# Flamingo block, first cross-attention group as two pairs: a new order of the start on every engine

## The diff under test

Group 0 of the cross-attention is cut into two parts of two batch elements each, so there are five parts (2, 2, 4, 4, 4), and the tensors' slices, semaphore values and bank waits go by part. Parts 1 and 2 have banks of their own for several stages. Each engine gets a straight program `first_parts` for the start, and the step pipeline now begins at n = -5 on TensorE, ScalarE and VectorE (-3 on GpSimd), with the remaining stages of parts 2 and 3 placed by hand in steps -5 to -1. The 24 small bias products (L540) go from step -2 into the start, after part 0's `mixed`, into another bank; the two products of the centred w1 for layer 1 go from the start into step -5, while those for layer 0 stay in the start. The load of the first layer's wqkv is issued ahead of the second half of x and ctx. GpSimd builds the rotary tables after part 0's context. Beside the first 12, the start has 16 unread matmuls in place of 20, at other places. VectorE's first `h_scaled` moves from step 5, behind `attn_residual` and `inverse`, to the end of step 4, ahead of `stack_in`; later groups keep their step. ScalarE's `norm_out` stands earlier in its step.

```diff
--- before.py
+++ after.py
...
+        PART = [(0, 0, 2), (0, 2, 2), (1, 0, GB), (2, 0, GB), (3, 0, GB)]
+        UPTO = [2, 4, 8, 12, 16]
+
         def x_at(n, early):
 
             g, left = divmod(n + early, GB)
-            return g if left == 0 and 0 <= g < NG else None
+            return g + 1 if left == 0 and 2 <= g < NG else None
+
+        def items(p):
+            g, a, k = PART[p]
+            return range(a, a + k)
+
+        def batches(t, p):
+            g, a, k = PART[p]
+            return t[:, g * GB + a:g * GB + a + k, :]
+
+        def slots(t, p):
+            g, a, k = PART[p]
+            return t[:, a:a + k]
+
+        def bank_of(stage, p):
+
+            if stage in ("context_T", "values"):
+                return {1: KB, 2: TQ}.get(p, FB)
+            if stage in ("probs_T", "out_T"):
+                return KB if (stage, p) == ("probs_T", 1) else FB
+            if stage == "mixed":
+                return OB if p <= 2 else FB
+            if p in (1, 2):
+                return (QB, SB)[p - 1]
+            return OB if p < 2 or (stage == "scores" and p == 3) else FB
+
+        def part_of(stage, p, parts=128, width=128):
+            g, a, k = PART[p]
+            return ps[0:parts, bank_of(stage, p), a * 128:(a + k) * 128].rearrange("p (b n) -> p b n", b=k)[:, :, 0:width]
...
+            sp.dma_start(wqkv_raw[:, 0, :], wqkv[:, 0, :]).then_inc(ld_wqkv[0], 16)
             sp.dma_start(xt[:, 2 * GB:, :], x[:, 2 * GB:, :]).then_inc(ld_x[2], 16)
             sp.dma_start(ct[:, 2 * GB:, :], ctx_768[:, 2 * GB:, :]).then_inc(ld_c[2], 16)
-            sp.dma_start(wqkv_raw[:, 0, :], wqkv[:, 0, :]).then_inc(ld_wqkv[0], 16)
...
+            def first_parts():
+                context_in(0)
+                turn_tables()
+                context_in(1)
+                bias_gated()
+                add_bias(0)
+                context_in(2)
+                normed(2)
+                add_bias(1)
+                context_in(3)
+
...
+            unread(4, TQ)
...
+            pe.wait_ge(set_out, 1)
+            unread(4)
...
+                if m.i == 0:
+                    pe.wait_ge(x_p, UPTO[1])
+                if m.i == 2:
+                    pe.wait_ge(x_out, 4)
+                elif m.b % GB == 0 and m.layer == 0:
+                    pe.wait_ge(x_out, 2 * (m.b // GB) + (4 if m.i > 0 else 2))
...
             def bias_products():
                 pe.wait_ge(ld_w1, 16)
                 pe.wait_ge(ld_small, 16)
-                pe.wait_ge(x_res, 2 * GB)
                 for l in range(DEPTH):
                     for s in range(2):
                         for c, (o, m) in enumerate(CH):
                             k = l * 6 + s * 3 + c
-                            last = mm(ps[0:m, OB, k:k + 1], w1_raw[:, l, s * HID + o:s * HID + o + m], lgb[:, 1, l:l + 1],
+                            last = mm(ps[0:m, SA, k:k + 1], w1_raw[:, l, s * HID + o:s * HID + o + m], lgb[:, 1, l:l + 1],
                                       start=True, stop=True)
                 last.then_inc(b1_ps, 1)
 
-            def centred_w1():
-
-                pe.wait_ge(ld_w1, 16)
-                pe.wait_ge(cen_ready, DEPTH)
-                pe.wait_ge(set_out, 4)
-                pe.wait_ge(bob_sum, 1)
-                for l in range(DEPTH):
-                    for s in range(2):
-                        mm(ps[:, (SA, SB, TQ, TK)[2 * l + s], 0:HID], cen_g[:, l, :], w1_raw[:, l, s * HID:(s + 1) * HID],
-                           start=True, stop=True).then_inc(w1_ps, 1)
-
-            def constants_out():
-                pe.wait_ge(set_out, 4)
-                pe.wait_ge(bob_sum, 1)
-                pe.wait_ge(layer_w1, 2 * DEPTH)
-                pe.wait_ge(ld_wqkv[0], 16)
+            def centred_w1(l, s):
+
+                if (l, s) == (0, 0):
+                    pe.wait_ge(ld_w1, 16)
+                    pe.wait_ge(cen_ready, DEPTH)
+                    pe.wait_ge(set_out, 4)
+                elif (l, s) == (1, 0):
+                    pe.wait_ge(layer_w1, 1)
+                elif (l, s) == (1, 1):
+                    pe.wait_ge(b1_done, 3)
+                mm(ps[:, (TK, SB, TK, SA)[2 * l + s], 0:HID], cen_g[:, l, :], w1_raw[:, l, s * HID:(s + 1) * HID],
+                   start=True, stop=True).then_inc(w1_ps, 1)
 
             def last_weights():
-                bias_products()
                 pe.wait_ge(ld_wo, 16)
                 pe.wait_ge(ld_w2, 16)
+
+            def first_parts():
+                tokens_T(0)
+                context_T(0)
+                unread(2)
+                queries(0)
+                values(0)
+                unread(1)
+                x_scores(0)
+                tokens_T(1)
+                context_T(1)
+                unread(2)
+                queries(1)
+                unread(3)
+                probs_T(0)
+                values(1)
+                x_scores(1)
+                mixed(0)
+                bias_products()
+                out_T(0)
+                centred_w1(0, 0)
+                centred_w1(0, 1)
+                probs_T(1)
+                pe.wait_ge(ld_wqkv[0], 16)
...
-                    tokens_T(g)
+                if n == -3:
+                    mixed(2)
...
+                if n == -5:
+                    mixed(1)
+                    tokens_T(2)
+                    context_T(2)
...
+                if n == -4:
+                    probs_T(2)
+                    tokens_T(3)
+                    context_T(3)
...
+                if n == -5:
+                    out_T(1)
+                    queries(2)
+                    centred_w1(1, 0)
+                    centred_w1(1, 1)
+                    values(2)
+                    x_scores(2)
...
+                if n == -3:
+                    queries(3)
+                if n == -2:
+                    values(3)
+                    out_T(2)
...
-            pipeline(step, -13, ITEMS - 2, before={-5: constants_out, B - 5: lambda: pe.wait_ge(ld_wqkv[1], 16)})
+            first_parts()
+            pipeline(step, -5, ITEMS - 2, before={B - 5: lambda: pe.wait_ge(ld_wqkv[1], 16)})
             pipeline(tail_step, ITEMS - 2, ITEMS)
...
+                if n == -5:
+                    w1_out(0)
+                    norm_out(1)
+                    tokens_out(2)
+                    context_affine(2)
+                    results(1)
+                    norms(3)
+                    queries_out(2)
+                    w1_out(1)
+                    values_out(2)
+                if n == -4:
+                    probs_out(2)
+                    tokens_out(3)
+                if n == -2:
...
+            def first_parts():
+                norms(0)
+                tokens_out(0)
+                context_affine(0)
+                norms(1)
+                queries_out(0)
+                values_out(0)
+                tokens_out(1)
+                exps(0)
+                context_affine(1)
+                queries_out(1)
+                probs_out(0)
+                values_out(1)
+                norm_out(0)
+                norms(2)
+                exps(1)
+                results(0)
+                probs_out(1)
+
+            first_parts()
+            pipeline(step, -5, ITEMS)
             G = TAIL
...
+            def mixing_constants():
 
                 dve.wait_ge(ld_pack, 16)
                 V.tensor_copy(bvm[:], col["bv"].to_broadcast([128, 128])).then_inc(bvm_ready, 1)
                 dve.wait_ge(m_ps, 1)
                 V.tensor_copy(m_raw[:], ps[:, SA, 0:DC + 1]).then_inc(m_ready, 1)
                 V.tensor_scalar(m_s[:], ps[:, SA, 0:DC + 1], col["g1"], None, ALU.mult).then_inc(set_out, 1)
+
+            def value_constants():
+
+                dve.wait_ge(ub_ps, 1)
+                V.tensor_copy(ub[:], ps[0:DC + 1, TK, 0:1]).then_inc(set_out, 1)
                 dve.wait_ge(wvo_ps, 1)
                 V.tensor_copy(wvo[:], ps[0:DC, SB, 0:D]).then_inc(set_out, 1)
+
+            def bias_constants():
+
                 V.tensor_tensor(cen[:], idn, ones[:], ALU.subtract).then_inc(set_out, 1)
                 dve.wait_ge(bvo_ps, 1)
                 V.tensor_tensor(bob[:], ps[:, TQ, 0:D], bo_b, ALU.add).then_inc(bob_sum, 1)
-                dve.wait_ge(ub_ps, 1)
-                V.tensor_copy(ub[:], ps[0:DC + 1, TK, 0:1]).then_inc(set_out, 1)
...
-                if n == -14:
-                    first_normed()
-                if (g := {-18: 0, -14: 1, -10: 2, -7: 3}.get(n)) is not None:
-                    stats_c(g)
-                    stats_x(g)
-                if n == -14:
-                    scaled_centre()
+                if n == -5:
+                    stack_in(1)
+                    stats_x(3)
+                if n == -4:
+                    sums(2)
+                if n == -3:
+                    stats_out(2)
+                if n == -2:
+                    maxima(3)
                 if on(0):
                     attn_residual(at(0))
                 if on(2):
```

(236 more changed lines are left out.)

309 lines of the change are left out of this document (118 added, 191 removed).

## The program it belongs to

```python
# x (16, 128, 128), ctx (16, 120, 96), float32
def xattn(m1, m2):                      # m1 = layernorm(x)
    q = layernorm(m1, ln1) @ Wq + bq
    k = layernorm(m2, ln2) @ Wk + bk
    v = layernorm(m2, ln2) @ Wv + bv
    return softmax(q @ k.T * 128**-0.5) @ v @ Wo + bo
x = x + tanh(g_xattn) * xattn(layernorm(x), ctx_768)
# then, on layernorm(x), two layers, gated by tanh(g_ffn):
def layer(x):
    h = shift_token(x)
    q, k, v = split(h @ wqkv)           # 8 heads of 64
    q, k = rotary_xpos(l2norm(q) * qs, l2norm(k) * ks)
    x = x + local_attention(q, k, v) @ wo   # window 64
    h = layernorm(shift_token(x)) * lg + lb
    a, g = split(h @ w1 + b1)
    return x + (a * gelu(g)) @ w2 + b2
```

## The kernel as it stood

| | |
|---|---|
| median of 3 runs | 376.0 us (375.58 to 381.12) |
| the profiled execution: its time, its span | 376.6 us, 374.8 us |
| TensorE matmul busy | 350.3 us, 93% |
| ScalarE busy | 309.1 us, 82% |
| VectorE busy | 293.6 us, 78% |
| GpSimd busy | 207.6 us, 55% |

### One profiled run, no edit

One profiled execution on the slowest core, in us unless ns is written; L12 is line 12 of the kernel. 1 busy time (PEld: TensorE's weight loads), 2 busy tenths in 40 slices (PEclk: granted clock), 3 DMA queues, 4 the chain that ended last, 5 costly groups with the idle time before them and its releaser, 6 DMA issues.

```text
span 374.8 us, 9057 instructions
## 1 busy us (share of the span) xinstructions
PE 350.3 (93%) x3038; PEld 233.7 (62%) x3038; DVE 293.6 (78%) x1172; ACT 309.1 (82%) x910; POOL 207.6 (55%) x222
## 2 busy tenths in 40 slices
PE   6987798998996999999999999999999998998976
PEld 6774475676764556655765576657665766575554
DVE  3767998998997669986998699869986998594343
ACT  3467689999995899998999899989998998799531
POOL 1666757677663447664776377637763776163000
PEclk9899999999997999999999999999999999999999
DMA  7900000000000000000000000000000000000001
GB/s 239 347 22 1 2 1 3 3 1 2 2 3 0 2 0 3 2 1 2 3 2 0 3 1 3 2 3 0 2 3 0 3 2 3 28 2 3 29 2 56
DMA packets 2547, 7.31 MB, mean 19 GB/s; under 512 B 413, under 2 KB 653, under 8 KB 2501
## 3 DMA queue, kind: packets, MB, share of 16 engines
q1 hardware_dynamic: 1701, 4.41, 3.5%
q10 hardware_dynamic: 720, 1.99, 1.6%
q0 software_dynamic: 80, 0.33, 0.3%
HBM read 5.68 MB, written 1.05 MB: 18 GB/s over the span
## 4 chain that ended last, share of the span: by engine, by line
PE 60%; DVE 15%; ACT 10%; issue 3%; DVEq 0%; ACTq 0%
PE ps L409 16%; PE ps L671 7%; PE ps L644 7%; PE ps L703 6%; PE ps L696 6%; PE ps L584 5%; ACT pp L923 4%; PE ps L585 4%; PE ps L619 4%; DVE pp L1169 3%; DVE cs L1150 2%; DVE sn L1153 2%; DVE ss L1161 1%; PE ps L636 1%; ACT sqr L842 1%
## 5 line engine op out<-in xcount | busy, mean ns | idle before, releaser
L409 PE MATMUL ps<-wqkv_raw,xs 128*128 128x512 f32 x192 | 100.3, 623 | 2.8 <-DVE sn L1153 2.7
L923 ACT ACTIVATE pp<-pp,nm 128x128 f32<-128x128 f32 x256 | 99.0, 394 | 0.1
L344 POOL TENSOR_TENSOR cs<-cs,sn 128x512 f32<-128x512 f32 x64 | 81.5, 1275 | 7.8 <-DVE sn L1153 7.3
L337 POOL TENSOR_TENSOR pp<-pp,pri 128x512 f32<-128x512 f32 x64 | 66.3, 1040 | 18.5 <-DVE pri L1176 17.8
L1169 DVE CUSTOM_DVE_ANT_0 pp<-ps,tb,rr 128x128 f32<-128x128 f32 x256 | 74.4, 347 | 0.5
L356 POOL TENSOR_SCALAR ssc<-ss 128x16 f32<-128x16 f32 x32 | 7.8, 244 | 92.9 <-DVE ss L1161 92.9
L1150 DVE TENSOR_TENSOR cs<-ps,ctab 128x512 f32<-128x512 f32 x64 | 43.8, 685 | 9.6 <-ACT sqr L842 9.4
L923 ACT ACTIVATION_READ_ACCUMULATOR pp<-pp,nm 128x1 f32 x256 | 49.5, 193 | 0.0
L409 PEld LDWEIGHTS ps<-wqkv_raw,xs 128*128 128x128 f32 x192 | 31.0, 189 | 28.0 <-issue 23.3
L671 PEld LDWEIGHTS ps<-rT 64*128 64x128 f32 x512 | 32.0, 191 | 23.1 <-issue 23.1
L1161 DVE TENSOR_REDUCE ss<-sqr 128x16 f32<-128x1024 f32 x32 | 38.5, 1204 | 9.8 <-ACT sqr L842 9.8
(11 more groups left out here) (140 smaller groups left out, 569.8 us busy)
## 6 DMA issues: line engine op xcount, KB each, us to landing
wqkv_raw<-in_wqkv_dram SPq DMA_DIRECT2D x2, 768.0 KB, 15.4
out_dram<-shared SPq DMA_DIRECT2D x4, 256.0 KB, 2.3
w_raw<-in_w_dram ACTq DMA_DIRECT2D x1, 682.0 KB, 8.6
xt<-in_x_dram SPq DMA_DIRECT2D x2, 256.0 KB, 6.7
wo_raw<-in_wo_dram ACTq DMA_DIRECT2D x1, 512.0 KB, 10.9
xt<-in_x_dram SPq DMA_DIRECT2D x1, 512.0 KB, 12.1
w_raw<-in_w_dram ACTq DMA_DIRECT2D x1, 384.0 KB, 14.2
ct<-in_ctx_dram SPq DMA_DIRECT2D x2, 180.0 KB, 7.8
```

What stands on the lines that cost most here:

```text
L337: T(pp[m.j][:, a, :, :], pp[m.j][:, a, :, :], pri[m.j][:, a * 4:a * 4 + 4].unsqueeze(2).to_broadcast([128, PAIRS, 128]), ALU.mult).then_in ...
L344: T(cs[m.j][:, part], cs[m.j][:, part], sn[m.j][:, part], ALU.add).then_inc((aq_done, ak_done)[s], 1)
L409: mm(ps[:, bank, :], xs[:, m.b, 0:N], wqkv_raw[:, m.layer, part * INNER:(part + 1) * INNER], start=True, stop=True).then_inc((q_ps, k_ps, ...
L923: A(pp[m.j][:, a, c, :], pp[m.j][:, a, c, :], ACT.Exp, bias=nm[m.j][:, a * 4 + c:a * 4 + c + 1], scale=-1.0, accum_out=psum_[m.j][:, a * 4 ...
```

## A guess before measuring

It took a chain of small dependent stages to bound the kernel up to about 50 us, and TensorE from 60 us, except for one hole. 376.0 - 3 (start) - 5 (hole) = 368.0 us, range 362.5 to 373.

## Measured

The kernel now needs 3.7% more time.

The changed kernel took 391.67 us, median of 4 runs (390.73 to 391.94), against 375.79 us for the kernel before beside it: ratio 1.0372, 95% interval 1.0324 to 1.0419. By the two medians it is about 15.9 us slower. The ratio is not their quotient (1.0423): it answers to about 377.6 us for the kernel before, whose four runs lay between 375.28 and 381.12 us, and by it the loss is about 14 us. The sign is clear, the size is 14 to 16 us. The profiled span grew from 374.8 to 390.2 us, 15.4 us.

A forecast was written before the change was run, and what follows sets the result against it.

The forecast's parts named there:

- The first projection comes 2 to 3 us earlier: Start: the projection at 30.41 us waits for a group of four; pairs wait half of each stage, 2 to 3 us.
- What comes earlier stays, less 1.5 us given back; net 3 us: Start: more small operations on ScalarE and VectorE and crowded steps -5 to -2 return about 1.5 us; net 3 us.
- The stages of small work are bound by a chain, so halves help: Up to about 50 us: small dependent stages form a chain; with two pairs, the second fills the gaps.
- The 24 bias products cost 2.29 us on the chain and fit a gap of the start, 2 us saved: At 49.78 us: products taking 2.29 us move into TensorE's gap behind `mixed` in the start, saving about 2 us.
- Moving `h_scaled` frees the 3.60 us hole and the slow matmuls behind it, 5.6 us: TensorE's hole at 117.75 us: earlier `h_scaled` frees 3.6 us and about 2 us of slow matmuls; 5 us kept.
- The slower case: hand-placed stages stall in one fixed order, 379 us: Start stalls on ScalarE and VectorE lose 3 us, a hole of the same size stays: 379 us; slower 0.03.

The follow-up runs named there:

- two single swaps: Each on the changed kernel: item 1's k ahead in TensorE's step -4, 389.38 us; part 4's norms behind item 0's evacuation on ScalarE, 390.01 us.

## Looking back

### Why the prediction was wrong

The main cause of the loss (14 to 16 us), shown for about half of it, is the order of the pieces in the new start. Each engine runs its program in order, and TensorE, ScalarE, VectorE and GpSimd each meet, ahead of the next piece of an item (one batch element in the self-attention), a piece of another part of the cross-attention that waits for another engine. The attention of the first item, item 0, starts 19.76 us late (84.12 against 64.36 us): 9.22 us are lost up to its scores (55.40 against 46.18 us) and 10.54 us from the scores to the attention.

The first half is shown. Up to the scores VectorE, ScalarE and GpSimd were busy for about as long as in the kernel before or less (31.68 for 31.51 us, 24.58 for 25.14, 23.26 for 25.81), which speaks against more small instructions on them as the cause. With three pieces moved and no work changed (the next item's k ahead of three cross-attention stages on TensorE, the norms of the last part behind the evacuation of item 0's transposed q and k on ScalarE, the squares of item 0's k ahead on ScalarE) the scores started 7.86 us earlier and the kernel took 384.67 us, 6.7 us less by the ratios (1.0194 where the change has 1.0372). TensorE's lower clock, partly a result of these waits, is the second part: 42 matmuls that nobody reads, put into its holes, held it at full up to 50 us and gave 5.4 us back (386.22 us). The two overlap, and their joint effect was not measured.

The second half is not shown. In the run with three pieces moved the attention is still 12.06 us late (76.42 against 64.36 us), and 28.88 us pass from scores to attention where the kernel before had 18.18 us. Two waits of 4.16 and 3.97 us were seen there and have the same form, and the clock was 0.82 in that stretch; VectorE was also busy for 6.0 us more up to the attention (53.59 against 47.62 us). Which of these is the rest stays open.

Point by point:

- *The first projection comes 2 to 3 us earlier.* Right in direction and too small: 6.54 us (23.87 for 30.41 us).
- *What comes earlier stays, less 1.5 us given back; net 3 us.* This step failed. It took an early first projection for an early first item. The work left at that moment tells more: the kernel before had the tokens of batch elements 4 to 7 at 19.93 us, ahead of the first projection; the changed one has them at 27.04 us, behind it. Between the first projection and item 0's scores TensorE's order had six stages of the cross-attention before and has twelve now, each of which can wait. Item 0 needed 33.95 us from projection to attention before (64.36 - 30.41) and 60.25 us after. The give-back was put at 1.5 us, without a row for it, and was 26.3 us (60.25 - 33.95), which turned the 6.54 us gained into 19.76 us lost.
- *The stages of small work are bound by a chain, so halves help.* In line with the earlier first projection. But the prediction took the chain to last up to about 50 us, from a row that ends at 40 us (VectorE busy for 7.33 of 10 us, TensorE for 6.47), and did not ask which engine's order could use the room. Between 40 and 50 us the kernel before had VectorE busy nearly all the time, 9.96 us; in the same stretch the changed one has 2.15 us.
- *The 24 bias products cost 2.29 us on the chain and fit a gap of the start, 2 us saved.* They did fit behind `mixed` (the stage behind them had its VectorE input at 19.98 us and started at 20.09 us); what the old place then gave back was not measured by itself. Unforeseen was the clock: it fell about where they ran, and the centred w1 behind them took 2.61 us, against 1.31 us for the same four instructions at full clock at 30.44 us. With unread matmuls (whose result nobody uses) between the products, item 0's k started 2.03 us earlier (25.89 for 27.92 us).
- *Moving `h_scaled` frees the 3.60 us hole and the slow matmuls behind it, 5.6 us.* The mechanism held in the traces: from the first row of deviations to the first feed-forward product 15.11 us became 8.82 us, and 8.81 or 8.82 us in every version run. That is 6.29 us, where 5.6 us was estimated and 5 us kept. The move was not run alone, so that this move and not the other shifts did it is argued from the wait that vanished.
- *The slower case: hand-placed stages stall in one fixed order, 379 us.* The stalls in the start came, and were far larger: this case had 3 us lost in the start and a hole of the same size left, where the start lost 19.76 us at the attention and 21.08 us at the first row of deviations, and the hole went. Its 379 us would still have been within 2% of the kernel before; slower by over 2% had a chance of 0.03.

The sum by landmarks: 21.08 us late at the first row of deviations (109.25 became 130.33 us), 6.29 us back from there to the first feed-forward product, 0.6 us more to the end, 15.4 us of span.

On the clock: the trace of the changed kernel shows 0.50, 1.2 GHz in place of 2.4, after TensorE had stood for 5.07 us (34.4 to 39.45 us). The Trainium skill, "TensorE: Matmul & The Clock Gate", Part 1, says that "the default state is throttled, and activity releases the throttle"; here the trace agrees, as with TensorE's holes filled the stretch from 32 to 50 us was granted 1.00. Not all that the profile counts as busy did that: see the last section.

On the queues: in the changed kernel ScalarE's evacuation of item 0's transposed q and k stood behind a wait of 7.15 us for statistics that it does not use. The Trainium skill, "Perfetto Trace Analysis", in what it says of TensorE's profile, states that "ACT/DVE/GPSIMD are strict FIFO"; ScalarE's wait agrees, and VectorE's of 6.62 us for the next item's squares, with part 4's statistics behind it.

### What to carry to other kernels

Judge a new start by the moment when the pipeline runs at its pace, not by its first useful matmul: list what work is left at the first item and which engine's in-order queue it will stand in. When pieces are placed by hand, ask of each what it waits for and what independent piece stands behind it; two single swaps moved the wait to the next piece (1.5 and 1.9 us by the ratios, neither clear of noise), and three together gave 6.7 us. How much of that is the third, which was not run alone, is open. Where TensorE must wait in a start, its clock is a second cost on top.

### What the runs showed of the hardware

TensorE's clock fell while it was busy. Rows by 2 us of the kernel after:

```profile
16.00:18.00 2.00, 2.00 (x22) 2.00 (x21) 1.91 (x14) 0.44 (x2) 0.13 (x1) 1.00 1.01 264
18.00:20.00 2.00, 2.00 (x15) 2.00 (x14) 1.75 (x11) 1.20 (x6) 0.00 (x0) 0.60 0.62 236
20.00:22.00 2.00, 1.72 (x6) 1.11 (x7) 1.96 (x13) 1.33 (x6) 1.84 (x3) 0.50 0.00 0
```

From 16.96 to 20.2 us it ran the 24 bias products of one column each (3.27 us busy), and the clock went from 1.00 to 0.60 in the second row with no idle time in either, and to 0.50 in the third. With two unread matmuls of 128 columns ahead of each six, the stretch from 18 to 26 us had 1.00. In the kernel before the same products, at 49.6 us with other matmuls on both sides, left the clock at 1.00:

```profile
50.00:52.00 2.00, 2.00 (x22) 1.99 (x21) 1.97 (x7) 1.97 (x10) 0.00 (x0) 1.00 0.02 4
```

In the run with three pieces moved the clock fell a little later, from 1.00 in the second row's stretch to 0.56 in the third's, where TensorE also had short idle times (0.62 and 0.41 us).
